# Channel mixing: balancing the first half during the load, with 48 of 64 row statistics of the second half made on ScalarE

### What is the reference?

```python
def ffn(x):                                   # x = layernorm(input); result is added with weight 0.5
    x_norm = x * rsqrt(mean(x * x, -1) + RMS_EPS)
    H_res_logits = (x_norm @ W_res.T).reshape(B, T, 4, 4) + H_res_base
    H_pre  = softmax(x_norm @ W_pre.T  + H_pre_base)
    H_post = softmax(x_norm @ W_post.T + H_post_base)
    H_res = sinkhorn_log(H_res_logits, 50 iterations, tau=0.1)   # rows and columns balanced in turn
    H_res = (1 - g) * I + g * H_res
    x_streams = x.reshape(B, T, 4, 512)
    y = einsum('btnc,btn->btc', x_streams, H_pre) @ W_branch
    return einsum('btij,btjc->btic', H_res, x_streams) + einsum('btc,btn->btnc', y, H_post)
x = x + 0.5 * ffn(layernorm(x))
x = x + scan_block(layernorm(x))
x = x + 0.5 * ffn(layernorm(x))
```

### What does the change do?

The statistics of the first half become complete, and are turned to tokens, after 12 of the 16 pairs of groups have been transposed; the softmax functions of the first half and its first round are set among the last 4 pairs in ScalarE's order. VectorE makes `bn_stats` for 16 rows of the second half; for the other 48, ScalarE sums each row and sums the squares of its deviations (two passes of 128 x 512 with an accumulated output), between the rounds of the first half's balance. What follows from these statistics is made on VectorE while the first half's coefficients are replicated, and turned to tokens by TensorE after the first `branch` of the mix. ScalarE mixes two groups of the first half before the softmax functions of the second, and the last round of the second half comes after the last two groups.

```diff
@@ TensorE
+                if half == 0:
+                    values_to_tokens(1)        # in mix(half), after branch(begin)
...
             for c in range(pairs + 2):
...
                 if c >= 2:
                     add_parts(c - 2)
+                if c == FIRST_PAIRS - 1:       # FIRST_PAIRS = 12
+                    values_to_tokens(0)
-            pe.wait_ge(s["row"], HALVES * 4)
...
+            pe.wait_ge(s["squares"], SUMMED)   # SUMMED = 48
@@ ScalarE
+            def sum_rows(begin, end):
+
+                for r in range(begin, end):
...
+                    A.activation(junk[r % len(junk)][:, :], xh[:, r, :], ACT.Identity,
+                                 accum_out=m.row_sum[:, r - EARLY:r - EARLY + 1]).then_inc(s["sums"], 1)
...
+            def square_rows(begin, end):
+
+                for r in range(begin, end):
...
+                    A.activation(junk[r % len(junk)][:, :], xh[:, r, :], ACT.Square, bias=m.neg_mean[:, r - EARLY:r - EARLY + 1],
+                                 accum_out=m.mvc_late[:, 1, r:r + 1]).then_inc(s["squares"], 1)
...
-            with act.Fori(1, pairs // 2, 1) as i:
+            with act.Fori(1, FIRST_PAIRS // 2, 1) as i:
                 for h in range(2):
                     logits_of_pair(i * 2 + h, h)
+            softmax_functions(0)
+            for c in range(FIRST_PAIRS, pairs):
+                logits_of_pair(c, c % 2)
+                if c == FIRST_PAIRS + 1:
+                    absorb_functions(0, 0)
...
-            softmax_functions(0)
-            with act.Fori(0, ABSORBS, 1) as a:
-                absorb_functions(0, a)
+            absorb_functions(0, 1)
+            sum_rows(EARLY, EARLY + 20)        # EARLY = 16
+            absorb_functions(0, 2)
+            sum_rows(EARLY + 20, EARLY + 40)
+            absorb_functions(0, 3)
+            sum_rows(EARLY + 40, RH)           # RH = 64
+            row_means()
+            square_rows(EARLY, EARLY + 10)
+            absorb_functions(0, 4)
+            square_rows(EARLY + 10, EARLY + 30)
+            absorb_functions(0, 5)
+            square_rows(EARLY + 30, RH)
+            absorb_functions(0, 6)
             begin_mix(0)
+            for h in range(2):
+                mixed(h, h)
             softmax_functions(1)
-            with act.Fori(0, ABSORBS, 1) as a:
+            with act.Fori(0, ABSORBS - 1, 1) as a:
                 for h in range(2):
-                    mixed(a * 2 + h, h)
+                    mixed(a * 2 + 2 + h, h)
                 absorb_functions(1, a)
             mixed(GH - 2, 0, 1)
             mixed(GH - 1, 1, 0)
+            absorb_functions(1, ABSORBS - 1)
@@ VectorE
-            for half in range(HALVES):
-                token_statistics(nc, dve, m, s, xh, half)
...
-            for half in range(HALVES):
-                weights_of(half)
+            combine_halves(V, stat, m, m.bn, m.mvc[:, 0, :], m.mvc[:, 1, :])
+            token_variances(V, stat, m, s, m.mvc)
+            early_rows(0, 1)
+            token_squares(V, dve, stat, m, s, 0)
+            early_rows(1, 2)
+            token_rows(V, dve, stat, m, s, 0)
+            early_rows(2, 4)
...
+            tokens_in(0)
+            weights_of(0)      # inside: token_variances and token_squares of the second half
+            token_rows(V, dve, stat, m, s, 1)
+            tokens_in(1)
+            weights_of(1)
```

More of the change, by code:

```diff
@@ L58 @@
 STEPS = 30 + ABSORB_STEPS * ABSORBS
-STAT_STEPS = 21
+EARLY = 16
+SUMMED = RH - EARLY
+FIRST_PAIRS = 12
 EXP_AND_LN = "natural_log_exp_and_others"
@@ L275, in token_buffers, with combine_halves, token_variances @@
     m.part_sb = take(2 * GT)
[L278 to L298, removed]
+    m.bn_early = take(EARLY * 6).rearrange("p (r s) -> p r s", s=6)
+    m.mvc_late = take(2 * RH).rearrange("p (k r) -> p k r", k=2)
+    m.row_sum, m.neg_mean = take(SUMMED), take(SUMMED)
+def combine_halves(V, c, m, bn, mean2, squares):
+    dev, dev2 = m.dev[:, 0:bn.shape[1]], m.dev2[:, 0:bn.shape[1]]
+    c.done(V.tensor_tensor(mean2, bn[:, :, 1], bn[:, :, 4], ALU.add))
+    c.done(V.tensor_tensor(dev, bn[:, :, 1], bn[:, :, 4], ALU.subtract))
+    c.then(V.tensor_tensor(dev2, bn[:, :, 2], bn[:, :, 5], ALU.add))
+    c.then(V.tensor_tensor(dev, dev, dev, ALU.mult))
+    c.then(V.scalar_tensor_tensor(squares, dev, W / 4, dev2, ALU.mult, ALU.add))
+def token_variances(V, c, m, s, mvc):
+    c.done(V.transpose(m.mT[:, 0, :], mvc[:, 0, :]))
+    c.then(V.transpose(m.mT[:, 1, :], mvc[:, 1, :]))
     mT = m.mT[:, 0, :].rearrange("p (t j) -> p t j", j=STREAMS)
@@ L301, in token_statistics @@
     dT = m.dT.rearrange("p (t j) -> p t j", j=STREAMS)
-    rstd, shift, scale, scaled_shift, mean = (m.tok[:, k, :] for k in range(5))
     c.then(V.tensor_reduce(m.sum16, mT, AX.X, ALU.add))
-    c.done(V.tensor_scalar(mean, m.sum16, 1.0 / (2 * STREAMS), None, ALU.mult))
+    c.done(V.tensor_scalar(m.tok[:, 4, :], m.sum16, 1.0 / (2 * STREAMS), None, ALU.mult))
     c.then(V.tensor_scalar(m.t16, m.sum16, 1.0 / STREAMS, None, ALU.mult))
@@ L310, in token_statistics, with token_squares @@
     V.tensor_scalar(m.ve, m.var16, 1.0 / D, LN_EPS, ALU.mult, ALU.add).then_inc(s["ve"], 1)
+def token_squares(V, e, c, m, s, half):
+    rstd, shift, mean = m.tok[:, 0, :], m.tok[:, 1, :], m.tok[:, 4, :]
     e.wait_ge(s["pow"], half * 2 + 1)
@@ L317, in token_statistics, with token_rows @@
     V.tensor_scalar(m.msq, m.t16, RMS_EPS, None, ALU.add).then_inc(s["ve"], 1)
+def token_rows(V, e, c, m, s, half):
+    scale, scaled_shift, mean = m.tok[:, 2, :], m.tok[:, 3, :], m.tok[:, 4, :]
     e.wait_ge(s["pow"], half * 2 + 2)
@@ L325, in token_statistics @@
                     m.tokx[:, k * RT:(k + 1) * RT, :].rearrange("p t j -> p (t j)")).then_inc(s["row"], 1)
-    assert c.steps == STAT_STEPS, c.steps
 def ffn_program(nc, tag, s, src, dst, consts, w_logit, base, gate, w_branch):
@@ L386, in ffn_program @@
         turned = m.ps("turned", [P, W])
-        rp = m.ps("rp", [P, GH * SETS * 4])
+        rp_bank = m.ps("rp", [P, W])
+        rp = rp_bank[:, 0:GH * SETS * 4]
         xp = m.ps("xp", [P, W])
@@ L394, in ffn_program @@
         off_ps = turned[:, 0:Q * GH * 4]
-        shift_ps = turned[:, 0:HALVES * GH]
-        tokens_ps = rp[:, 0:4 * HALVES * GH]
+        tokens_ps = rp_bank[:, GH * SETS * 4:GH * SETS * 4 + 4 * GH]
+        shift_ps = rp_bank[:, GH * SETS * 4 + 4 * GH:GH * SETS * 4 + 5 * GH]
+        junk = [op[2], op[3], xp, yp]
         block = ctx.enter_context(nc.Block())
@@ L530, in add_parts, with values_to_tokens @@
                 mm.then_inc(s["logits"], 1)
[L532 to L540, removed]
-            pe.wait_ge(s["row"], HALVES * 4)
[L542 to L550, removed]
+            def values_to_tokens(half):
+                pe.wait_ge(s["row"], (half + 1) * 4)
+                pe.wait_ge(s["rp_free"], half * (Q + 1))
+                own = m.row[:, :, half * RH:(half + 1) * RH]
+                for q in range(Q):
+                    PE.matmul(shift_ps[q * TPR:(q + 1) * TPR, :], first_mask, own[:, 1, q::Q], start=True, stop=True)
+                for q in range(Q):
+                    for r in range(Q):
+                        part = slice(r * TPR, (r + 1) * TPR)
+                        mm = PE.matmul(tokens_ps[part, :].rearrange("p (k g) -> p k g", k=4),
+                                       deal_mask[part, (3 - q) * TB:(3 - q) * TB + TPR], own[part, :, q::Q],
+                                       start=(q == 0), stop=(q == Q - 1))
+                mm.then_inc(s["tokens"], 1)
             def coefficients_to_rows(half):
@@ L629, in mix @@
                         branch(n + 1)
+            pairs = HALVES * GH // 2
+            for c in range(pairs + 2):
+                if c < pairs:
+                    transpose_rows(2 * c)
+                    transpose_rows(2 * c + 1)
+                if 1 <= c <= pairs:
+                    logit_parts(c - 1)
+                if c >= 2:
+                    add_parts(c - 2)
+                if c == FIRST_PAIRS - 1:
+                    values_to_tokens(0)
             pe.wait_ge(s["branch"], 16)
+            pe.wait_ge(s["squares"], SUMMED)
             for half in range(HALVES):
@@ L688, in absorb_functions, with row_means @@
                 A.activation(pr[:, :, :], z[:, :, :], ACT.Exp).then_inc(s["given"], 1)
+            def sum_rows(begin, end):
+                for r in range(begin, end):
+                    if r % Q == 0:
+                        act.wait_ge(s["loaded"][r // Q % 2], 16 + (GH + r // Q) // 2 * 16 + 16)
+                    if r >= EARLY + len(junk):
+                        act.wait_ge(s["sums"], r - EARLY - len(junk) + 1)
+                    A.activation(junk[r % len(junk)][:, :], xh[:, r, :], ACT.Identity,
+                                 accum_out=m.row_sum[:, r - EARLY:r - EARLY + 1]).then_inc(s["sums"], 1)
+            def row_means():
+                act.wait_ge(s["sums"], SUMMED)
```

(44 more changed lines are left out.)

### What did one profiled run look like?

How to read it: one execution, slowest core, us unless ns; L and a number is a source line. 1 busy time by engine, 2 the same in 40 slices (tenths; PEclk the granted TensorE clock), 3 DMA queues, 4 the chain that set the end, 5 groups by cost and what they waited for, 6 DMA issues and landing times. The chain is left out here.

```text
span 4166.0 us, 101471 instructions
## 1 busy us (share of the span) xinstructions
PE 3403.9 (82%) x32920; PEld 2501.9 (60%) x32920; DVE 3472.4 (83%) x5527; ACT 2506.6 (60%) x4962; POOL 2671.5 (64%) x2449
## 2 busy tenths in 40 slices
PE   9128857959998998998998998999999999840788
PEld 7002224537777777777777777777777777630222
DVE  7879217049999999999999999999999999688850
ACT  6114437757776776776776776777677666530444
POOL 0001110039998999998999999999999999200111
PEclk9559888979999999999999999999999999875889
DMA  8107469542112212212312211221221111640555
GB/s 322 57 21 222 102 184 362 215 80 70 50 38 62 60 40 62 60 40 51 70 39 48 64 50 41 64 55 38 63 59 39 39 39 37 226 158 0 173 131 142
DMA packets 362395, 382.75 MB, mean 92 GB/s; under 512 B 80781, under 2 KB 212493, under 8 KB 361613
## 3 DMA queue, kind: packets, MB, share of 16 engines
q1 hardware_dynamic: 240078, 240.94, 20.0%
q10 hardware_dynamic: 121856, 135.82, 11.6%
HBM read 240.91 MB, written 135.79 MB: 90 GB/s over the span
## 5 line engine op out<-in xcount | busy, mean ns | idle before, releaser
L1421 POOL TENSOR_TENSOR scan_ch<-scan_hs,scan_c_bc 128x512 f32<-128x512 f32 x2048 | 2531.7, 1277 | 288.4 <-DVE scan_hs L1382 227.9
L1382 DVE TENSOR_TENSOR_SCAN scan_hs<-scan_decay,scan_h_last,scan_bx 128x512 f32<-128x512 f32 x2048 | 2438.3, 1259 | 28.0 <-ACT scan_decay L1248 18.0
L1248 ACT ACTIVATE scan_decay<-scan_neg_dt,scan_a_pos 128x512 f32<-128x512 f32 x2048 | 1394.3, 711 | 5.5 <-DVE scan_hs L1382 5.5
L1463 PE MATMUL scan_bx<-scan_b_diag,scan_u_time 64*128 64x128 f32 x16384 | 1199.5, 286 | 198.6 <-DVE scan_hs L1382 191.0
L1463 PEld LDWEIGHTS scan_bx<-scan_b_diag,scan_u_time 64*128 64x128 f32 x16384 | 1003.6, 189 | 399.2 <-DVE scan_hs L1382 319.5
L1482 PE MATMUL scan_acc<-scan_ident,scan_ch 128*128 128x128 f32 x8192 | 1190.6, 282 | 5.0 <-POOL scan_ch L1421 2.2
L1482 PEld LDWEIGHTS scan_acc<-scan_ident,scan_ch 128*128 128x128 f32 x8192 | 884.8, 141 | 246.8 <-POOL scan_ch L1421 73.0
L461 POOL TENSOR_TENSOR ffn_pre_blk<-ffn_const,ffn_ms 128x128 f32<-128x128 f32 x64 | 27.6, 434 | 632.4 <-DVE ffn_ms_off L901 376.6
L1218 ACT ACTIVATE scan_ln1p<-scan_work 128x512 f32<-128x512 f32 x128 | 76.7, 599 | 309.5 <-PE scan_work L1440 309.5
L590 PE MATMUL ffn_yp<-ffn_wb,ffn_xpT 128*128 128x512 f32 x512 | 250.6, 635 | 0.0
L554 PE MATMUL ffn_turned<-ffn_hoff,ffn_const 128*128 128x256 f32 x8 | 4.8, 707 | 293.6 <-DVEq L885 293.6
(11 more groups left out here) (170 smaller groups left out, 3507.2 us busy)
## 6 DMA issues: line engine op xcount, KB each, us to landing
ffn_xh<-x_dram SPq DMA_DIRECT2D x32, 1024.0 KB, 5.9
x<-ffn_mixed_rows ACTq DMA_DIRECT2D x128, 256.0 KB, 3.9
project_xh<-x SPq DMA_DIRECT2D x32, 1024.0 KB, 7.4
normed<-project_xT ACTq DMA_DIRECT2D x8, 4096.0 KB, 15.4
scan_xn<-normed SPq DMA_DIRECT2D x128, 256.0 KB, 4.0
scan_x_blk<-x SPq DMA_DIRECT2D x128, 256.0 KB, 3.4
scan_c_bc<-projected SPq DMA_DIRECT2D x32, 1024.0 KB, 9.6
x<-scan_o_sb ACTq DMA_DIRECT2D x128, 256.0 KB, 3.9
```

Source lines behind the costliest of these rows:

```text
L1248: A.activation(decay[:, n % RSLOTS, :], neg_dt[:, j % 2, :], ACT.Exp, scale=a_pos[:, j % DT, n:n + 1]).then_inc(s["decay"], 1)
L1382: V.tensor_tensor_scan(hs[:, n % HSLOTS, :], decay[:, n % RSLOTS, :], bx[n // 2 % 2][:, n % 2::2], h_last[:, j % DT, n:n + 1], ALU.mult, A ...
L1421: POOL.tensor_tensor(ch[:, n % GSLOTS, :], hs[:, n % HSLOTS, :], c_bc[:, par, n, :], ALU.mult).then_inc(s["scaled"], 1)
L1463: mm = PE.matmul(bx[p % 2][:, first:first + P], u_time[rows, j % 2, a, :], b_diag[rows, par, p, a, :, :].rearrange("p t e -> p (t e)"), st ...
```

### How long did it take before?

| what | value |
|---|---|
| measured time | 4168.17 us |
| profiled execution: its own time / its span | 4167.82 us / 4166.0 us |
| busy share of the span, PE / DVE / ACT / POOL | 82% / 83% / 60% / 64% |
| 100 to 150 us: busy PE, DVE, ACT | 17.72, 36.16, 12.21 us |
| 150 to 200 us: busy PE, DVE, ACT | 0.00, 46.93, 2.18 us |
| 200 to 250 us: busy PE, DVE, ACT | 0.00, 46.93, 2.18 us |
| 350 to 400 us: busy PE, DVE, ACT | 38.71, 46.94, 22.48 us |
| 500 to 550 us: busy PE, DVE, ACT | 47.95, 0.00, 28.57 us |
| wait of VectorE for the first replicated coefficients, first half / second half | 2.68 us / 8.12 us |

### What was expected?

VectorE was taken to bound both balances of a mixing stage. Second coefficients at 250 + 32.5 + 145 + 11 = 438.5 instead of 455.7 us: about 17 us per stage, 34 for two, less a few: 4137 us, 4122 to 4154.

### What happened to the run time?

The edit saved 1.1% of the run time.

The changed kernel takes 4119.53 us, the median of 4 runs (4115.31 to 4123.29), against 4167.61 us for the kernel before beside it: the ratio is 0.9887, with a 95% interval of 0.9869 to 0.9904. The profiled execution took 4116.15 us and has a span of 4114.3 us.

What follows compares the result with a forecast made beforehand.

Steps and rivals of the forecast that it cites:

- Gain of 34 us at the start of the balance: First half's balance in a mixing stage: could begin after the 12th pair, at 91.5 us instead of 125.4, 34 us earlier.
- The 48 rows leave VectorE, but from a stretch that the load bounds, so they give nothing by themselves.: VectorE during the load: taking 48 rows' statistics off it was claimed to gain nothing on its own.
- Cost of 2 us for the statistics between the replicated coefficients: End of the first balance: statistics set between replicated coefficients cost about 2 us; first coefficients near 250 instead of 281.8.
- 20 us given back, because two groups are mixed ahead of the second half's softmax: ScalarE after the first coefficients: second half's first function comes 32.5 us after them instead of 12.5, 20 us later.
- 145 us from that exponential to the end of the balance, and 11 us to the second coefficients: Second half's balance: VectorE needs the same 145 us to the last product, then 11 us; second coefficients at 438.5 us.
- Two stages alike, each 17 us shorter, and a deduction of 3 us for mutual waits in the load: Both mixing stages: about 17 us net each, 34 together, less a few for ScalarE and VectorE waiting on each other.
- The way to the other side, a pass of 1.3 us: ScalarE between rounds: 20 accumulating passes at 1.3 us overrun each gap by about 9 us; near 4210 us; slower 0.05.

### Why was the prediction right in its direction and too small in its size?

**The main cause.** VectorE's balance of the first half is the first link of a chain that nothing else in the stage can replace, and it starts 35.8 us earlier in the first mixing stage (89.5 for 125.4 us). Of this gain 34.8 us reach the first coefficients, 20.8 the second ones and 21.0 the end of the stage; with 25.4 from the second mixing stage that is 46.4 of the 48 us. That start needs two things at once: the statistics of the first half turned to tokens after 12 of the 16 pairs of groups, and VectorE's queue free at that moment. With the early turn kept and all 64 rows given back to VectorE the balance began only 14.0 us earlier (111.4), and the kernel took 4160.07 us beside 4159.94 for the kernel before (ratio 0.9998), so without the 48 rows on ScalarE the change as a whole is worth nothing. With the turn moved from pair 12 to pair 14 it took 4143.42 us (0.9954, against 0.9887), 28 us more for a start that is 12.9 us later in the first stage and 15.8 us in the second.

How an event in the first stage moves the next, in us from the start of the span ("coefficients": those that TensorE replicates before a half is mixed; "exponential, second half": ScalarE's first function for the second half; the stage ends with VectorE's first instruction of the next one):

| | start of the balance | first coefficients | exponential, second half | second coefficients | stage ends |
|---|---|---|---|---|---|
| before | 125.36 | 281.82 | 294.27 | 455.71 | 596.8 |
| before, second trace | 122.74 | 279.18 | 294.32 | 455.73 | 597.0 |
| changed | 89.53 | 247.04 | 279.00 | 434.95 | 575.9 |
| changed, but all rows on VectorE | 111.35 | 268.48 | 300.16 | 456.10 | 598.3 |
| changed, but softmax functions of the second half ahead of the first two groups | 88.15 | 245.08 | 262.81 | 423.35 | 561.2 |
| changed, but turn at pair 14 | 102.46 | 259.30 | 291.32 | 447.48 | 589.5 |

**Gain of 34 us at the start of the balance.** Right in mechanism, 1.8 us too small. From the start of the 12th pair's logit matmuls to the balance the prediction allowed 6 us; it took 4.4 (85.1 to 89.5). Of the 35.8 us, 14.0 come with the early turn alone, which takes the small operations on the statistics off the end of the load; the other 21.8 come only with the 48 rows gone.

**"The 48 rows leave VectorE, but from a stretch that the load bounds, so they give nothing by themselves."** Wrong, and it is the step whose reading matters most. It is true of the kernel before, where VectorE waited for the load. In the changed kernel a row of the second half that is left in VectorE's queue ahead of the balance holds the balance until that row is loaded: with all rows back on VectorE the last `bn_stats` at 107.1 us stands ahead of the first product at 111.4, though the tokens had left TensorE at 88.2. The forecast start at 91.5 us used the rows' absence while its text called it worthless.

**Cost of 2 us for the statistics between the replicated coefficients.** They cost 0.3 us at most: from the last Ln of the first balance to the coefficients 15.2 us for 15.0 in the first stage, 14.9 for 15.0 in the second. Most of them stand where VectorE waited for TensorE anyway; a wait of 2.68 us before the first replicated coefficients became one of 0.21 behind ten small operations.

**20 us given back, because two groups are mixed ahead of the second half's softmax.** Right: 32.0 us from coefficients to exponential, for 32.5 forecast and 12.5 before. The 12.5 is not fixed: in the second trace of the kernel before it was 15.1, as TensorE ran its first `branch` at the lower granted clock (5.88 us for 3.60), and a balance that began 2.6 us sooner moved nothing behind it. With the functions put ahead of the two groups the changed kernel took 4100.3 us (ratio 0.9854), 14 us less (3 to 25 by the intervals). The change pays this price in each stage for nothing; the one thing that it buys, TensorE free at the end of the second balance, is a wait of 8.1 us that becomes 2.6.

**145 us from that exponential to the end of the balance, and 11 us to the second coefficients.** Right: from 279.00 to the end of the balance's last product at 424.17 it took 145.2 us, and 10.8 from there.

**Two stages alike, each 17 us shorter, and a deduction of 3 us for mutual waits in the load.** This step failed, and with it the number: 34 less 3 made 31, and 48 were measured. The first stage gained 21.0 us (575.9 for 596.8), 4.0 more than the 17: the start and the statistics above make 3 of them. The second gained 25.4, 8.4 more than the 17: from its first VectorE instruction to the end of the span it takes 572.7 us, for 598.1 and 598.2 in the two traces of the kernel before. 21.0 + 25.4 = 46.4 of the 48 us are so accounted for; the rest is within the spread of the projection, which the change doesn't touch (236.8 to 245.3 us in six executions).

The load of the second stage is longer than that of the first (100.3 and 106.1 us of issues against 96.0 and 98.5, in the two traces of the kernel before). The kernel before waited for all of it, and its balance starts 4.5 to 6.9 us later after the first issue of the load than in the first stage. The changed kernel needs 12 of the 16 pairs, and its balance starts as early as in the first stage (86.3 us after the first issue, for 86.1). So the second stage's balance starts 37.6 to 42.5 us earlier, and its second coefficients come 26.6 to 29.2 us earlier, for 20.8 in the first stage. That is where its larger gain begins, but its size is not worked out in full: the two traces of the kernel before differ by 4.9 us in that start and not in the length of the stage, as the one with the later start has 1.8 us less between coefficients and exponential (12.5 for 14.3) and 2.7 us less from the second coefficients to the end (136.2 for 138.9; 140.0 in the changed kernel). Why this part varies, and why the end of the second load is slower, wasn't tried.

The deduction for waits was too large. In the functions of the softmax VectorE waited 0.3 to 0.6 us for each function of ScalarE, as in the kernel before. Only the Ln of the second round came late in the first stage, a wait of 0.93 us for 0.38, and the seven rounds took 0.8 us more there; in the second stage the wait was 0.38 us.

**The way to the other side, a pass of 1.3 us.** It did not come: a summing pass is 0.61 us from start to start, the 0.6 that the prediction took from the length of a copy, and a squaring one 0.70. A gap with 20 passes in it left 4.5 to 5.0 us of waiting.

### What carries over to other kernels?

- Work taken off an in-order engine is worth what stands behind it in the queue, not its own length: ask which instruction of the critical chain comes next on that engine and what the removed one would have waited for.
- Parts of a change can be worth much more together than one by one: here the early turn to tokens alone brought the first coefficients 13.3 us earlier, the new order of groups took all of that back, and only with the rows moved to ScalarE was there a gain. Undo the part that looks idle before the other is credited.
- When a chain is started earlier, look at what the new order puts into its middle: 14 of the 34.8 us won by the first coefficients were lost there, and putting two groups back behind six short functions returned 14 us over the two stages.

### What did the runs show of the hardware?

A ScalarE pass with an accumulated output stands in the trace as two instructions, 0.58 us for 128x512 and 0.19 us for the read of the accumulator; the passes follow each other every 0.61 us, where plain copies out of PSUM do so about every 0.5 us (270.73 and 271.23), so that a pass with an accumulated output costs about 0.1 us more here (the copies read PSUM and the passes SBUF, which was not told apart). The Trainium skill, "VectorE: DVE Perf Modes", section "Two Vector instructions with no wait between them", says the same of VectorE, that an operation which also writes out its accumulator is two instructions; here it is ScalarE on which the rows show it.

TensorE's clock moves the start of a mix by 1 to 3 us, and not in the same way each time. In the changed kernel TensorE has no matmul from 414 to 424 us, shortly before the second coefficients; in the variant with the softmax functions of the second half ahead of the first two groups it works nearly up to them. Busy time and granted clock by stretch, changed kernel, first and second stage:

```profile
core 0: us, PE busy (x) PEld busy (x) DVE busy (x) ACT busy (x) POOL busy (x), PEclk, DMA share, GB/s
...
414.00:424.00 10.00, 0.00 (x0) 0.00 (x0) 9.00 (x39) 0.72 (x2) 0.00 (x0) 0.50 0.44 105
424.00:434.90 10.90, 6.31 (x34) 1.29 (x34) 4.88 (x11) 0.00 (x0) 0.00 (x0) 0.50 0.00 0
434.90:449.00 14.10, 11.89 (x40) 4.11 (x40) 0.05 (x1) 2.83 (x5) 3.88 (x14) 0.60 0.00 1
449.00:469.00 20.00, 19.48 (x174) 7.32 (x171) 0.00 (x0) 11.50 (x20) 4.80 (x18) 1.00 0.44 106
...
3974.30:3988.40 14.10, 11.92 (x40) 4.13 (x40) 0.02 (x1) 2.74 (x5) 3.88 (x14) 0.60 0.01 2
```

and the variant with the functions before the groups:

```profile
412.00:423.30 11.30, 6.80 (x42) 1.54 (x42) 4.70 (x10) 2.47 (x5) 0.00 (x0) 0.68 0.56 142
423.30:437.00 13.70, 11.48 (x76) 3.67 (x80) 0.05 (x1) 3.74 (x6) 4.29 (x15) 0.77 0.00 1
437.00:457.00 20.00, 19.48 (x144) 7.14 (x140) 0.00 (x0) 10.60 (x18) 4.41 (x17) 1.00 0.48 114
...
3945.10:3956.40 11.30, 6.92 (x38) 1.28 (x34) 4.75 (x10) 2.42 (x4) 0.00 (x0) 0.50 0.42 102
3956.40:3970.10 13.70, 11.58 (x32) 4.24 (x32) 0.00 (x0) 1.97 (x3) 3.88 (x14) 0.53 0.01 2
```

In the stretch without a matmul the granted clock is 0.50 (1.2 of 2.4 GHz), it is 0.60 on average over the first 14 us of the last mix, and 1.00 behind that. The Trainium skill, "TensorE: Matmul & The Clock Gate", section "What's actually happening", has it that the default state is the throttled one and that activity releases it; the trace agrees.

In the first stage of the variant, where TensorE had worked until shortly before, the clock at the start of the last mix is 0.77. There the copy of the first group's `y` starts 11.2 us after the second coefficients (434.56), for 13.2 in the changed kernel (448.14), and the stage ends 137.9 us after them for 140.9. In the second stage this does not come again: TensorE had worked as long before (6.92 us of 11.30), at 0.50, and the clock in the last mix is 0.53; `y` comes after 14.1 us for 13.3, and the end after 140.3 us for 140.0. So the order of the groups gains nothing by the clock that both stages show, and the 2 to 3 us of the first stage can be chance. The kernel before shows as much without any change: in the same 14 us of its second stage's last mix the granted clock was 0.76 in one trace and 0.56 in the other.
